# Layer 0 of a two-layer kernel: Q's stack partly copied on engines, its second half placed later, and the turns reordered

**Profiler page.** The page is one execution under the profiler, slowest core; times in us unless marked ns, Lnnn a source line. Parts: engine busy times, 40 slices in busy tenths (PEclk is TensorE's granted clock), DMA queues, the critical chain, the costliest instruction groups (busy, mean ns, idle before and its releaser), DMA issues. The chain is left out here.

```text
span 1853.1 us, 33064 instructions
## 1 busy us (share of the span) xinstructions
PE 1694.5 (91%) x10983; PEld 1265.3 (68%) x10983; DVE 1141.9 (62%) x2007; ACT 717.8 (39%) x1514; POOL 812.7 (44%) x806
## 2 busy tenths in 40 slices
PE   5558989999788999999999999999999999889998
PEld 4323434335677878878878878878878878767776
DVE  6467767721486676676576676576676576543444
ACT  4225545565115515415415425425325325431211
POOL 4039999500065255255255265255255353133331
PEclk9679999999999999999999999999999999989999
DMA  6920000000111001001001001001001001011111
GB/s 125 117 41 2 2 1 1 2 2 12 34 39 29 13 18 35 8 18 35 7 18 35 7 18 36 6 18 41 1 18 41 1 18 52 3 55 41 34 31 46
DMA packets 38716, 49.09 MB, mean 26 GB/s; under 512 B 12373, under 2 KB 20789, under 8 KB 38565
## 3 DMA queue, kind: packets, MB, share of 16 engines
q1 hardware_dynamic: 38586, 47.21, 11.5%
HBM read 37.56 MB, written 2.10 MB: 21 GB/s over the span
## 5 line engine op out<-in xcount | busy, mean ns | idle before, releaser
L1463 DVE TENSOR_TENSOR ptnl<-ps,ptnh 128x512 fp32r<-128x512 f32 (+1 forms) x320 | 204.0, 638 | 135.6 <-ACT ptnh L1381 130.0
L1381 ACT ACTIVATE ptnh<-ps 128x512 fp32r<-128x512 f32 (+1 forms) x320 | 177.6, 555 | 268.4 <-PE ps L1307 265.4
L666 ACT ACTIVATE pt<-ps 128x512 f32<-128x512 f32 x288 | 171.8, 597 | 178.3 <-PE ps L479 90.2
L817 DVE TENSOR_REDUCE negm<-ps 128x128 f32 (+13 forms) x256 | 186.6, 754 | 83.3 <-PE ps L455 70.1
L71 PE MATMUL ps<-xth,wh 128*128 128x512 f32 (+1 forms) x560 | 225.3, 402 | 5.7 <-POOL wl L1878 4.1
L73 PE MATMUL ps<-xth,wl 128*128 128x512 f32 (+1 forms) x560 | 222.9, 398 | 0.0
L72 PE MATMUL ps<-xtl,wh 128*128 128x512 f32 (+1 forms) x560 | 222.8, 398 | 0.0
L1451 DVE TENSOR_REDUCE negm<-ps 128x1 f32<-128x768 f32 (+3 forms) x224 | 183.5, 819 | 33.3 <-PE ps L1285 30.7
L71 PE MATMUL ps<-ptnh,vh 128*128 128x256 f32 x576 | 183.8, 319 | 9.9 <-DVE ptnl L1463 9.4
L980 POOL TENSOR_SCALAR onehot<-idx,lutl 128x512 f32<-128x512 bf16 x64 | 128.2, 2003 | 98.0 <-DVEq L805 91.6
L73 PE MATMUL ps<-ptnh,vl 128*128 128x256 f32 x576 | 161.3, 280 | 0.0
(11 more groups left out here) (218 smaller groups left out, 3849.3 us busy)
## 6 DMA issues: line engine op xcount, KB each, us to landing
raw<-in_w SPq DMA_DIRECT2D x48, 256.0 KB, 2.6
raw<-in_wo SPq DMA_DIRECT2D x32, 256.0 KB, 2.7
qstack<-qpart SPq DMA_DIRECT2D x56, 128.0 KB, 15.5
raw<-in_gate_main SPq DMA_DIRECT2D x10, 256.0 KB, 2.7
raw<-in_up_main SPq DMA_DIRECT2D x10, 256.0 KB, 2.8
raw<-in_down_main SPq DMA_DIRECT2D x10, 256.0 KB, 2.6
resid<-in_x SPq DMA_DIRECT2D x4, 512.0 KB, 5.1
out<-resid SPq DMA_DIRECT2D x8, 256.0 KB, 2.0
```

The source lines that it names most:

```text
L666: nc.scalar.activation(pt[:, at, :], ps[:, TB[at], :], ACT.Exp).then_inc(exp_done, 1)
L817: nc.vector.tensor_reduce(negm[:, t % 2, bass.ds(h, 1)], ps[:, m_bank(t, j):m_bank(t, j) + 4 // m_slots(t), :].rearrange("p b c -> p (b c) ...
L1381: nc.scalar.activation(ptnh[:, i % PT_RING, 0:w], ps[:, b, 0:w], ACT.Copy).then_inc(high_ready, 1)
L1463: nc.vector.tensor_tensor(ptnl[:, i % PT_RING, 0:w], ps[:, b, 0:w], ptnh[:, i % PT_RING, 0:w].bitcast(F32), ALU.subtract).then_inc(low_rea ...
```

**Timings so far.**

- median of 3 runs: 1855.44 us (1854.67 to 1855.77)
- the profiled execution: 1854.87 us, span 1853.1 us, mean granted TensorE clock 0.968
- busy, share of the span: PE 1694.5 us (91%), PEld 1265.3 (68%), DVE 1141.9 (62%), ACT 717.8 (39%), POOL 812.7 (44%)
- attention of layer 0, from the stack to its last group: about 35 us to 448 us

**Reference program.**

```python
q = (xn @ Wq).reshape(1, 1024, 32, 16)
kv = xn @ Wkv; k, v = kv[..., :16], kv[..., 16:]
scores = einsum('bqhd,bkd->bhqk', q, k) * 16 ** -0.5 + slopes[h] * (pos_k - pos_q)
scores = where(causal, scores, -inf)
out = einsum('bhqk,bkd->bqhd', softmax(scores), v).reshape(1, 1024, 512)
x = x + out @ Wo + ffn0(xn)      # ffn0: weights looked up from 4-bit codes (8-bit where a token's norm is over 64)
```

**Patch.** Part A: SP places three bands of a chunk (0, 1 and 6) by DMA. Bands 2 and 3, and 4 and 5, are copies of bands 0 and 1 as pairs of 32 partitions; DVE makes both for chunks 2 and 3 and the first for chunks 0 and 1, POOL the second for chunks 0 and 1 and both for chunks 4 to 7. Part B: on SP, the chunks 4 to 7 are placed after the first maxima rows (t = 0) and ahead of the load of Wo; PE waits for them ahead of tile 2, not of tile 1. Part C: in group 6, `turn` goes ahead of `m_turn`, `m_turn` one score pass later, it waits for one more `normalise`, and `turn` no longer waits for the split in that group; DVE normalises ahead of the split. Part D: POOL splits Wo after 4 codes, not 8.

```diff
-NIBBLES = 8
+EARLY_CODES = 4
+        q_copied = [sem("q_copied_dve"), sem("q_copied_pool")]
-        Q_PLACED = 16 * len(QPARTS)
+        BANDS = (0, 1, 6)
+        Q_PLACED = 16 * len(BANDS)
+        def pair_copy(n, copy):
+            cols = (slice(8 * (n % QT), 8 * (n % QT) + 8), slice(n // QT * BLK, (n // QT + 1) * BLK))
+            return qstack[32 * copy:32 * copy + 32, cols[0], cols[1]], qstack[0:32, cols[0], cols[1]]
+        def stacked(eng, n):
+            eng.wait_ge(q_placed[n], Q_PLACED)
+            eng.wait_ge(q_copied[0], DVE_COPIES[n])
+            eng.wait_ge(q_copied[1], POOL_COPIES[n])
+        DVE_COPIES, POOL_COPIES = (1, 2, 4, 6) + (6,) * QT, (1, 2, 2, 2) + tuple(range(4, 4 + 2 * QT, 2))
@@ SP
-            for n in range(NQ):
+            def place_q(n):
                 qt, b = n % QT, n // QT
                 for part in range(3):
                     sp.wait_ge(kq_part[part], q_index(n) + 1)
-                    for r, taken in enumerate(QPARTS):
-                        if taken == part:
-                            sp.dma_start(qstack[HD0 * r:HD0 * (r + 1), 8 * qt:8 * qt + 8, b * BLK:(b + 1) * BLK],
-                                         q_slot(part, n)).then_inc(q_placed[n], 16)
+                    r = BANDS[part]
+                    sp.dma_start(qstack[HD0 * r:HD0 * (r + 1), 8 * qt:8 * qt + 8, b * BLK:(b + 1) * BLK],
+                                 q_slot(part, n)).then_inc(q_placed[n], 16)
+            for n in range(QT):
+                place_q(n)
                 if t == 0:
+                    for n in range(QT, NQ):
+                        place_q(n)
                     load_wo()
@@ PE
                 if t:
                     pe.wait_ge(m_split, 3 * t)
-                    pe.wait_ge(head_done, HG0 * t - MORE)
+                    pe.wait_ge(head_done, HG0 * t - MORE + 1)
@@ unit_group
-                    side.insert(min(1, len(side)), lambda: m_turn(t + 1))
+                    turn_maxima = lambda: m_turn(t + 1)
+                    side.insert(min(2, len(side)), turn_maxima)
                 if not (t == 0 and head):
-                    after = steps.index(side[min(1, len(side) - 1)]) + 1 if turned_here else 3
-                    steps.insert(min(after, len(steps) - 1), lambda: turn(t, hg))
+                    at = min(3, len(steps) - 1, steps.index(turn_maxima) if turned_here else 3)
+                    steps.insert(at, lambda: turn(t, hg))
@@ turn
-                pe.wait_ge(m_split, 3 * min(t + (2 if isinstance(hg, int) and hg >= HG0 - MORE else 1), ST))
+                pe.wait_ge(m_split, 3 * min(t + (2 if isinstance(hg, int) and hg > HG0 - MORE else 1), ST))
@@ first maxima
-                    pe.wait_ge(q_placed[hg // 2], Q_PLACED)
+                    stacked(pe, hg // 2)
@@ tiles
-                if t == 1:
+                if t == 2:
                     for n in range(QT, NQ):
-                        pe.wait_ge(q_placed[n], Q_PLACED)
+                        stacked(pe, n)
@@ DVE
+            def copy_pair(n, copy):
+                dve.wait_ge(q_placed[n], Q_PLACED)
+                nc.vector.tensor_copy(*pair_copy(n, copy)).then_inc(q_copied[0], 1)
             k_parts(0)
-            for n in range(QT):
-                q_parts(n)
+            q_parts(0)
+            q_parts(1)
+            q_parts(2)
+            copy_pair(0, 1)
+            q_parts(3)
+            copy_pair(1, 1)
             k_parts(1)
-            for n in range(QT, NQ):
+            copy_pair(2, 1)
+            copy_pair(2, 2)
+            q_parts(4)
+            copy_pair(3, 1)
+            copy_pair(3, 2)
+            for n in range(QT + 1, NQ):
                 q_parts(n)
             def group(t, hg):
                 beside = maxima_beside(t, hg)
+                first = (0,) if turns_maxima(t, hg) else range(4)
                 if beside:
-                    maxima(*beside, (0,))
-                if turns_maxima(t, hg):
-                    split_max(t + 1)
-                if beside:
-                    maxima(*beside, (1, 2, 3))
+                    maxima(*beside, first)
                 if t or not (isinstance(hg, int) and hg == 0):
                     normalise(t, hg)
+                if turns_maxima(t, hg):
+                    if beside:
+                        maxima(*beside, (1,))
+                    split_max(t + 1)
+                    if beside:
+                        maxima(*beside, (2, 3))
@@ POOL
+            copied = Count(q_copied[1])
+            def copy_pair(n, copy):
+                pool.wait_ge(q_placed[n], Q_PLACED)
+                pool.wait_ge(q_copied[1], copied.inc(nc.gpsimd.tensor_copy(*pair_copy(n, copy))))
+            pool.wait_ge(xb_ready, ST)
+            for n in range(2):
+                copy_pair(n, 2)
+            for n in range(QT, NQ):
+                for copy in (1, 2):
+                    copy_pair(n, copy)
-            codes(0, CODES_L // 2)
+            codes(0, EARLY_CODES)
-            codes(CODES_L // 2, CODES_L)
+            codes(EARLY_CODES, CODES_L)
```

**Predicted.** PE's waits were taken to bound the kernel: for maxima rows, turns and Wo's split. Terms of +11 (tile 1's start), -6 and -5 (part C) and -8.6 (part D) gave -8.6 against 1854.9, so 1846 us, range 1817 to 1861.

**Effect.** New time over old: 0.9936, so faster.

| | before | after |
|---|---|---|
| median us (lowest to highest, runs) | 1855.61 (1854.67 to 1857.57, 4) | 1844.15 (1841.34 to 1846.31, 4) |
| the profiled execution, its span | 1854.87, 1853.1 | 1843.23, 1841.1 |
| layer 1 begins (its first L132 on DVE) | 503.59 | 491.30 |

The ratio is 0.9936, with a 95% interval of 0.9919 to 0.9953: 0.6% faster. The forecast was 1846.0 in 1817 to 1861. Layer 1 is not touched, yet its own length differs by up to 6 us between the profiled executions of these kernels (1349.5 before, 1349.8 after, up to 1355.5 in the experiments). So besides the medians I read where layer 1 begins: 12.3 us earlier.

A forecast was written before the change was run, and what follows sets the result against it.

The forecast's parts named there:

- T: Issue time of the first maxima rows' DMAs, 83.9 us before the change; forecast 2 us later.
- the first wait: PE's 16.6 us wait for the first maxima rows behind 56 queued bands; its removal starts tile 0 14.4 us earlier for equal T.
- The copies: Price of one 4096-element bf16 copy in placing the chunks: 3.6 us on POOL, 1.2 us on DVE.
- The alternation: POOL's eight copies and DVE's code steps in tile 0 take turns, each blocking the other; +11 us at tile 1's start.
- the third rival: Part C's stalls only move, to m_turn or a wait for a bank; 11 us missing, 1857 us; chance 0.1.
- its term: Part C's clock term: PE's clock no longer falls behind the stalls at the turns; -5 us, bounds 0 and -8.5.
- the mis-sized term: Part D at tile 4: the 6.6 us wait for Wo's split and some 2 us of slow PE go; -8.6 us.
- The fast one: Rival: POOL's copies don't hold DVE up, 1817 us, or are short at 1.9 us, 1829; the four shifts within 2 us; chance 0.27.
- The slow one: Rival: same alternation with longer copies, slower than before from 4.5 us a POOL copy, 1869 us at 6; chance 0.18.
- The case that had spoken against it: DVE's cast at 125.10 ran in its bare 0.21 us amid POOL's bf16 compare, against POOL holding DVE up.

The follow-up runs named there:

- e1: The changed kernel with POOL's eight copies for chunks 4 to 7 moved behind its wait for idx_ready; 1826.42 us, ratio 0.9844 to the kernel before.
- e4: The changed kernel with part D undone, POOL splitting Wo after 8 codes instead of 4; 1857.29 us, ratio 1.0002 to the kernel before.
- e7: The changed kernel with each of POOL's eight copies for chunks 4 to 7 made as two half-size copies; 1840.61 us, ratio 0.9910.
- e3: The changed kernel with part C undone, turns and DVE's group order as before; 1858.44 us, ratio 1.0008 to the kernel before.
- e6: The changed kernel with part A undone, all seven bands of all chunks by DMA and no copies; 1826.40 us, ratio 0.9834.
- e5: e1 with POOL's two copies for chunks 0 and 1 also replaced by DMAs of bands 4 and 5; 1823.37 us, ratio 0.9825.
- e9: The changed kernel with part B undone on SP, all eight chunks' three bands ahead of the first maxima rows; 1836.52 us, ratio 0.9895.
- e8: e5 with POOL's copies for chunks 4 to 7 behind tile 1's split and Wo's load behind tile 1's rows; 1822.26 us, ratio 0.9806.

**Why the prediction was right.**

**T and the first wait.** T + 2 was forecast, it is T + 1.4. In e1 to e4 and e7, which do the same ahead of the first rows, it is T + 0.0 to T + 1.0, so the profiled change is at the late end. The queue before the first rows is gone, and tile 0 begins 3.3 us after T (88.58), forecast 3.2. This is what the earlier trace rows had led to.

**The copies.** 3.6 us on POOL was taken, 3.59 measured; 1.2 on DVE, 1.22. That a bf16 copy costs POOL what a float32 one does was an assumption that no row had shown, and 0.9 us more would have turned the sign; here it held. Between the bounds of 1.9 and 16 us the row of the one POOL copy was the one to go by, with its step per element and not its proportion (4.1).

**The alternation.** This was the step on which the sign hung, and it is shown: by the shifts' 12.4 us (some 12 forecast), by e1, where they go when the copies go, and by e7, where their length follows the copy's. The term was +11 at tile 1's start; there the change is 9.0 us late (139.54 against 130.51), so it was 2 too high. Inside it, I had put 3.4 us of DVE's steps between POOL's copies. Seven of the eight took 3.59 us and one, behind DVE's mask, 4.47, with gaps of 0.06: together 30.05, 1.3 more than eight bare ones, as DVE's steps pass in the gaps and while the next copy begins. idx_ready is 8.5 us late, not 11. `m_turn` is 11.9 us late, because it waits 3.1 us behind `normalise` at tile 1 (1.0 before) and stands one score pass later; e3's stands 4.8 us earlier there. That is the third rival in small. One kind of step I had counted as free, L824, is held too (e7); it changed nothing here, as the copies had ended before it.

**Part C.** Forecast 11 us, measured 11.1 at layer 1's start (e3; its T is 1.4 us earlier, so this is rather too little). But not evenly: from one `m_turn` to the next the change is 3.4 us slower than e3 in tile 0, 1.1 faster and then 2.1 slower up to the fourth, and from there on faster by 4.7, 2.8, 3.6 and 2.8. In the early tiles PE waits for `normalise` instead, and 2.3 to 2.4 us for the rows of tiles 1 and 2. The clock moved as its term said: 1.00 from 173 us on, 0.90 to 0.96 without part C in 173 to 285 us. How the 11 us divide between waits and clock (6 and 5 in the forecast) was not measured.

**Part D.** Forecast 8.6, measured 10.7 (e4): the mis-sized term. I took the wait as in the earlier trace rows, 7.5 us on DVE; beside parts A, B and C it is 10.5, since the later idx_ready puts the split off by 7.7 us and part C lets DVE be only 4.7 late at tile 4.

**The sum.** 9.0 us at tile 1's start, less C's 11.1 and D's 10.7, makes -12.8 at layer 1's start; -12.3 was measured and -8.6 forecast. So parts A and B cost 2.0 less and part D was worth 2.1 more. The terms are not quite separate: 3.0 us of D's wait of 10.5 are there only with the other parts in. In the profiled executions the gain is 11.6 us instead of 8.6.

**The rivals.** The fast one falls by the shifts (not within 2 us). Where the hold meets only tile 1's split (e1), the kernel is at 1826, between that rival's 1817 and 1829; but e1 still has a hold in it, so it does not test these figures. The slow one falls by the copy of 3.59 us. The third falls by e3; its mechanism shows in tiles 0 to 2 only.

What I left unweighed: that the change's own parts could be pulled apart. Part B alone empties the queue ahead of the first rows and leaves 8.8 us of wait at tile 1 (e6). Against that kernel the copies, as the change has them, cost 17.8 us; placed behind the codes (e1) they come out even in the median, 3.3 us better at layer 1's start.

**What to carry to other kernels.**

Before an idle engine is given copies, ask which instructions of the neighbour engine that its own can hold up stand in the same stretch, and price each of those by the length of one copy, not by its own. Work moved to such an engine belongs where no step of its neighbour that it would hold up is awaited, and how much fits between two such awaited steps is to be counted (24 us here). Two edits against the same queue are to be timed apart: here one alone took 14.6 us off the first wait and handed 8 of them on to the next (e6), and the other, which was to save the rest, cost more than that where it stood.

**What the runs showed of the hardware.**

- **The hold does not depend on DVE's instruction alone.** The case that had spoken against it is explained by POOL's side. The changed kernel's timeline of all engines, at 193 and at 229 us:
```profile
193.02 2.04 POOL L1030 TENSOR_SCALAR onehot<-idx,lutl 128x512 f32<-128x512 bf16 x1
...
194.37 0.21 DVE L868 CAST mrows<-biasb 32x128 bf16<-32x128 f32 x1
194.62 0.28 DVE L870 TENSOR_TENSOR mrows<-biasb,mrows 32x128 bf16<-32x128 f32 x1
...
229.64 1.27 POOL L1033 TENSOR_TENSOR wl<-wl,onehot 128x512 f32<-128x512 f32 x1
229.74 1.32 DVE L870 TENSOR_TENSOR mrows<-biasb,mrows 32x128 bf16<-32x128 f32 x1
```
  POOL's TENSOR_TENSOR holds the subtraction until it has ended (1.32 us), and POOL's copies held it for 3.68. In the middle of POOL's compare and multiply of 2.0 us the same cast and subtraction take their bare 0.21 and 0.28 us. But that instruction is free in its middle only. In e5:
```profile
296.61 1.99 POOL L1026 TENSOR_SCALAR onehot<-idx,lutl 128x512 f32<-128x512 bf16 x1
296.85 0.52 DVE L871 CAST mrows<-biasb 32x128 bf16<-32x128 f32 x1
```
  In this and five more such places (e3 to e6, e9) a cast that begins 0.24 to 0.36 us into the compare ends 0.75 to 0.76 us after the compare's start, and four that begin 0.26 to 0.31 us before its end (e1, e4, e7, e8) end 0.07 to 0.08 us after its end, after 0.34 to 0.39 us: as if the compare held DVE in its first 0.76 us and at its end. The Trainium skill, "SBUF — State Buffer", section "Who interferes with whom", has an exclusive lock between a DVE instruction with two inputs in SBUF and a GpSimd instruction that reads SBUF; the trace agrees for copies and two-input instructions, and not for the middle of this compare. Why that is free was not tried.
- **A slow step is held too.** L824, which takes 0.39 us for 256 elements (1.5 ns each) where DVE's copies take 0.30 ns, took up to 1.97 beside a half copy (e7).
- **First come, first served, both ways.** The POOL copy that came behind DVE's mask took 4.47 us in the change, the shortest 3.59; a half copy beside the mask 2.83 instead of 1.89 (e7).
- **bf16 on POOL costs what float32 costs.** From a half copy to a whole one (e7 and the change) 2048 elements more take 1.70 us, 0.83 ns each, beside the 0.84 of its float32 instructions; DVE's 1.22 us for 4096 is 0.30 ns each.
